# A fused attention and top-1 FFN layer: order of the first loads and of the value blocks, and the router's path rewritten

## The diff under test

The biases of q and k come as contiguous [128, 8] arrays in place of a strided read of [1024]; bk and bv get semaphores of their own; the other constants are issued after the loads of the second group, and the third group's loads wait for the second half of Wv. The value blocks of a group are made half by half of Wv (four token tiles with one half, then with the other), and VectorE evicts the first group's between its normalisations of the second. In the router, TensorE reads the last two y tiles itself and adds them to `ysum`'s sum in PSUM; the eight scores are spread to all 128 partitions by one matmul with a diagonal, and VectorE works out the index on all partitions and writes it as int32.

```diff
-    bq_d = nc.dram_tensor("bq", [D], F32, kind="ExternalInput")
-    bk_d = nc.dram_tensor("bk", [D], F32, kind="ExternalInput")
+    bq_d = nc.dram_tensor("bq", [128, 8], F32, kind="ExternalInput")
+    bk_d = nc.dram_tensor("bk", [128, 8], F32, kind="ExternalInput")
...
     iota_d = nc.dram_tensor("iotap", [128, 1], F32, kind="ExternalInput")
-    rowc_d = nc.dram_tensor("rowc", [1, 16], F32, kind="ExternalInput")
...
     iotap = sb("iotap_s", [128, 1], F32)
-    rowc = sb("rowc_s", [1, 16], F32)
-    dsc = sb("dsc", [128, 64], F32)
+    rowc = sb("rowc_s", [128, 16], F32)
+    ones8b = sb("ones8b", [128, 8], BF16)
+    ones8r = sb("ones8r", [8, 128], F32)
+    score = sb("score", [128, 16], F32)
...
-    N_CONST = 7
+    N_CONST = 4
 
...
         for s in range(4):
             load_x(0, s)
-        sp.dma_start(out=iotap[:], in_=iota_d[:, :]).then_inc(s_const, 16)
-        sp.dma_start(out=rowc[0:1, :], in_=rowc_d[:, :]).then_inc(s_const, 16)
-        sp.dma_start(out=bqc[:], in_=bq_d.rearrange("(c p) -> p c", p=128),
-                     allow_slow_non_contiguous=True).then_inc(s_const, 16)
-        sp.dma_start(out=bkc[:], in_=bk_d.rearrange("(c p) -> p c", p=128),
-                     allow_slow_non_contiguous=True).then_inc(s_const, 16)
-        sp.dma_start(out=eyef[:], in_=eyef_d[:, :]).then_inc(s_const, 16)
-        sp.dma_start(out=bvrep, in_=bvr_d[:, :]).then_inc(s_const, 16)
-        sp.dma_start(out=dsc[0:1, 40:48], in_=br_d[:, :]).then_inc(s_const, 16)
+        sp.dma_start(out=bkc[:], in_=bk_d[:, :]).then_inc(s_bk, 16)
+        sp.dma_start(out=bqc[:], in_=bq_d[:, :]).then_inc(s_const, 16)
         for s in range(4):
             transpose_xn(0, s)
         for s in range(4):
             load_x(1, s)
+        sp.dma_start(out=bvrep, in_=bvr_d[:, :]).then_inc(s_bv, 16)
+        sp.dma_start(out=eyef[:], in_=eyef_d[:, :]).then_inc(s_const, 16)
+        sp.dma_start(out=iotap[:], in_=iota_d[:, :]).then_inc(s_const, 16)
+        sp.dma_start(out=rowc[:, :], in_=rowc_d[:, :]).then_inc(s_const, 16)
+        for s in range(4):
+            transpose_xn(1, s)
+        sp.wait_ge(s_wv[1], 16)
+        for s in range(4):
+            load_x(2, s)
         sp.dma_start(out=bprep, in_=bpr_d[:, :]).then_inc(s_bp, 16)
         for s in range(4):
-            load_x(2, s)
-        for s in range(4):
-            transpose_xn(1, s)
             load_x(3, s)
         store_xnT(0)
         for n in range(NS):
@@ -351,7 +350,7 @@
                 sp.wait_ge(s_kq, 2 * NS)
             elif k == 1:
                 sp.wait_ge(s_c, 2 * NS)
-                sp.wait_ge(s_ys, NSUB)
+                sp.wait_ge(s_rpe, 1)
                 for r in range(2):
                     sp.wait_ge(s_at[r], 16 * NS // 2)
                 for r in range(3):
@@ -453,11 +452,12 @@
         act.wait_ge(s_ms, 1)
         for k in range(4):
             ln_rstd(k)
-        act.wait_ge(s_const, 16 * N_CONST)
+        act.wait_ge(s_bk, 16)
         for i in range(8):
             kqev(i)
         for k in range(4, 8):
             ln_rstd(k)
+        act.wait_ge(s_const, 16 * N_CONST)
         for n in range(2 * NS):
             exps(n)
             if n + 8 < 2 * NS:
...
@@ -469,9 +469,6 @@
                 ln_rstd(NSUB + (m - 12) // 2)
         for k in range((NS - 12) // 2, NSUB):
             ln_rstd(NSUB + k)
-
-        act.wait_ge(s_rdve, 5)
-        act.activation(ebf[0:1, :], dsc[0:1, 10:11], AF.Copy).then_inc(s_ract, 1)
 
         act.wait_ge(s_gb1, 16)
         for q in range(NU1 + 1):
...
 
         def vev(idx):
-            g, s, half = idx // 8, (idx % 8) // 2, idx % 2
+            g, s, half = idx // 8, idx % 4, (idx % 8) // 4
             dve.wait_ge(s_vp, idx + 1)
+            if idx == 0:
+                dve.wait_ge(s_bv, 16)
             if g >= 2:
                 dve.wait_ge(s_c, 8 * (g - 1))
...
                 xn_stats(0, s + 1)
             xn_apply(0, s)
+        for s in range(4):
+            xn_stats(1, s)
+        for s in range(4):
+            xn_apply(1, s)
+            vev(2 * s)
+            vev(2 * s + 1)
         dve.wait_ge(s_const, 16 * N_CONST)
-        xn_stats(1, 0)
-        for s in range(4):
-            if s < 3:
-                xn_stats(1, s + 1)
-            xn_apply(1, s)
-        for i in range(8):
-            vev(i)
         for n in range(NS):
             g, i = n // 8, n % 8
             if 1 <= n <= NS - 8:
...
 
         dve.wait_ge(s_wr, 16)
-        c_pad = mark(dve.memset(prod8[0:8, 1024:1032], 0.0))
-        dve.wait_ge(s_d, c_pad)
         dve.wait_ge(s_rpe, 1)
-        dve.tensor_tensor(prod8[0:8, 0:512], PC[0:8, 0:512], wr8_sb[0:8, 0:512], ALU.mult)
-        c = mark(dve.tensor_tensor(prod8[0:8, 512:1024], PC[0:8, 512:1024],
-                                   wr8_sb[0:8, 512:1024], ALU.mult))
+        c = mark(dve.scalar_tensor_tensor(prod8[0:8, 0:1024], PC[0:8, 0:1024], 1.0,
+                                          wr8_sb[0:8, 0:1024], ALU.mult, ALU.mult,
+                                          accum_out=score[0:8, 15:16]))
         dve.wait_ge(s_d, c)
-        dve.reduce_sum(prod8[0:8, 1024:1025], prod8[0:8, 0:1024], axis=AXX
-                       ).then_inc(s_rdve, 1)
+        dve.tensor_scalar(diag[:, :], eyef[0:8, 0:8], score[0:8, 15:16], 1.0 / SEQ, ALU.mult,
+                          ALU.mult).then_inc(s_rdve, 1)
         dve.wait_ge(s_rpe, 2)
-        c = mark(dve.tensor_copy(dsc[0:1, 32:40], PKQ[0:1, 0:8]))
+        c = mark(dve.tensor_tensor(score[:, 0:8], PKQ[:, 0:8], rowc[:, 8:16], ALU.add))
         dve.wait_ge(s_d, c)
-        c = mark(dve.tensor_scalar(dsc[0:1, 48:56], dsc[0:1, 32:40], 1.0 / SEQ, None,
+        c = mark(dve.reduce_max(score[:, 8:9], score[:, 0:8], axis=AXX))
+        dve.wait_ge(s_d, c)
+        c = mark(dve.tensor_scalar(score[:, 0:8], score[:, 0:8], score[:, 8:9], -8.0, ALU.is_ge,
                                    ALU.mult))
         dve.wait_ge(s_d, c)
-        c = mark(dve.tensor_tensor(dsc[0:1, 0:8], dsc[0:1, 48:56], dsc[0:1, 40:48], ALU.add))
+        c = mark(dve.tensor_tensor(score[:, 0:8], score[:, 0:8], rowc[:, 0:8], ALU.add))
         dve.wait_ge(s_d, c)
-        c = mark(dve.reduce_max(dsc[0:1, 8:9], dsc[0:1, 0:8], axis=AXX))
+        c = mark(dve.tensor_reduce(erep[:], score[:, 0:8], AXX, ALU.min))
         dve.wait_ge(s_d, c)
-        dve.tensor_scalar(dsc[0:1, 16:24], dsc[0:1, 0:8], dsc[0:1, 8:9], None, ALU.is_ge
-                          ).then_inc(s_rdve, 1)
-        dve.wait_ge(s_rdve, 2)
-        dve.tensor_scalar(dsc[0:1, 24:32], dsc[0:1, 16:24], -8.0, None, ALU.mult
-                          ).then_inc(s_rdve, 1)
-        dve.wait_ge(s_rdve, 3)
-        c = mark(dve.tensor_tensor(dsc[0:1, 16:24], dsc[0:1, 24:32], rowc[0:1, 0:8], ALU.add))
-        dve.wait_ge(s_d, c)
-        dve.tensor_reduce(dsc[0:1, 9:10], dsc[0:1, 16:24], AXX, ALU.min).then_inc(s_rdve, 1)
-        dve.wait_ge(s_rdve, 4)
-        dve.tensor_scalar(dsc[0:1, 10:11], dsc[0:1, 9:10], 0.0, None, ALU.add
-                          ).then_inc(s_rdve, 1)
-        dve.wait_ge(s_rpe, 3)
-        dve.tensor_copy(erep[:], PKQ[0:128, 0:1]).then_inc(s_rdve, 1)
-        dve.wait_ge(s_rdve, 6)
-        dve.tensor_scalar(idxf[:, 0:1], erep[:], 2048.0, None, ALU.mult)
-        c = mark(dve.tensor_scalar(idxf[:, 2:3], erep[:], 128.0, None, ALU.mult))
-        dve.wait_ge(s_d, c)
-        dve.tensor_tensor(idxf[:, 1:2], idxf[:, 0:1], iotap[:], ALU.add)
-        dve.tensor_tensor(idxf[:, 3:4], idxf[:, 2:3], iotap[:], ALU.add).then_inc(s_idx, 1)
+        dve.tensor_scalar(idxw[:], erep[:], 2048.0, iotap[:], ALU.mult, ALU.add
+                          ).then_inc(s_idx, 1)
+        dve.tensor_scalar(idxb1[:], erep[:], 128.0, iotap[:], ALU.mult, ALU.add
+                          ).then_inc(s_idx, 1)
+        dve.tensor_copy(idxb2[:], erep[:]).then_inc(s_idx, 1)
 
         for b in range(2):
             for s in range(4):
@@ -867,8 +851,8 @@
             i_m.then_inc(s_kq, 1)
 
         def v_mm(idx):
-            g, s, half = idx // 8, (idx % 8) // 2, idx % 2
-            if idx < 2:
+            g, s, half = idx // 8, idx % 4, (idx % 8) // 4
+            if idx in (0, 4):
                 pe.wait_ge(s_wv[half], 16)
...
             i_m.then_inc(s_vp, 1)
 
-        pe.wait_ge(s_const, 16 * N_CONST)
         for i in range(8):
             kq_mm(i)
         for i in range(8):
             v_mm(i)
         pe.wait_ge(s_pconst, 32)
-        pe.wait_ge(s_ms, 6)
+        pe.wait_ge(s_ms, 7)
         for n in range(NS):
             feat_k(n)
             kq_mm(n + 8)
@@ -981,17 +964,22 @@
             if m >= 10:
                 proj_mm(m - 10)
 
+        pe.wait_ge(s_const, 16 * N_CONST)
         pe.wait_ge(s_cev, 2 * NS)
-        pe.wait_ge(s_ys, NSUB)
+        pe.wait_ge(s_ys, NSUB - 2)
         for half in range(2):
-            i_m = pe.matmul(PC[0:8, half * 512:half * 512 + 512], ones8f[:, :],
```

(53 more changed lines are left out.)

## The program it belongs to

```python
x = x + attn(layernorm(x))
x = x + ffn(layernorm(x))

def attn(x):                       # H = 16 heads of 64, F = 256 features
    q, k, v = x @ Wq + bq, x @ Wk + bk, x @ Wv + bv      # by heads
    qp, kp = exp(q @ wq_feat), exp(k @ wk_feat)
    context = einsum('bnhf,bnhd->bhfd', kp, v)
    out = einsum('bnhf,bhfd,bnh->bnhd', qp, context, 1 / (qp . kp.sum(tokens) + 1e-6))
    return out @ Wproj + bproj

def ffn(y):
    scores = y.mean(tokens) @ Wr + br                    # 8 experts, one choice a sequence
    e = argmax(scores)
    return relu(y @ W1[e] + b1[e]) @ W2[e] + b2[e]       # 1024 -> 4096 -> 1024
```

## Baseline

| | us |
|---|---|
| timed runs | 2929.57, 3366.34, 3370.03 |
| median of them | 3366.34 |
| profiled execution, its own time | 2907.42 |
| span in the profile (slowest core) | 2905.8 |
| PE busy | 2723.1 (94%) |
| DVE busy | 1441.8 (50%) |
| ACT busy | 1052.8 (36%) |
| POOL busy | 486.4 (17%) |

### Profiler output for the unedited kernel

The page is one execution under the profiler, slowest core; times in us unless marked ns, Lnnn a source line. Parts: engine busy times, 40 slices in busy tenths (PEclk is TensorE's granted clock), DMA queues, the critical chain, the costliest instruction groups (busy, mean ns, idle before and its releaser), DMA issues.

```text
span 2905.8 us, 49798 instructions; the slowest of 8 cores (2889.0 to 2905.8 us)
## 1 busy us (share of the span) xinstructions
PE 2723.1 (94%) x16588; PEld 1267.4 (44%) x16902; DVE 1441.8 (50%) x2584; ACT 1052.8 (36%) x1538; POOL 486.4 (17%) x241
## 2 busy tenths in 40 slices
PE   3999999999999999835999999999979999999999
PEld 1444444454444444412444444444434444444444
DVE  2444444424777776743655455545643333333333
ACT  1555666566555555412444444444400000000000
POOL 0000000101455555521000000000121111111111
PEclk9999999999999999967999999999999999999999
DMA  9666544415778877797323432343855555555553
GB/s 196 165 140 142 118 108 115 113 58 119 204 201 200 200 202 192 190 134 135 113 92 116 116 116 89 116 117 99 194 164 174 174 174 174 174 174 175 174 174 129
DMA packets 353434, 432.91 MB, mean 149 GB/s; under 512 B 215180, under 2 KB 285212, under 8 KB 340900
## 3 DMA queue, kind: packets, MB, share of 16 engines
q1 hardware_dynamic: 332660, 370.31, 47.5%
q0 software_dynamic: 11312, 25.84, 5.8%
q10 hardware_dynamic: 9216, 33.56, 2.8%
HBM read 236.84 MB, written 167.77 MB: 139 GB/s over the span
## 4 chain that ended last, share of the span: by engine, by line
PE 88%; DMA 4%; SPq 4%; DVE 2%; issue 2%; ACT 0%; POOL 0%; DVEq 0%; ACTq 0%; POOLq 0%
PE pf L1037 23%; PE pf L999 20%; PE pkq L865 15%; PE pvp L880 7%; PE pvp L952 7%; DMA hscr<-arena 3%; PE pf L892 2%; SPq L363 2%; PE pf L904 2%; PE pc L920 2%; PE pc L935 2%; PE pvp L1037 2%; PE pkq L1037 2%; PE pvp L999 2%; PE pkq L999 2%
## 5 line engine op out<-in xcount | busy, mean ns | idle before, releaser
L999 PE MATMUL pf<-arena 128*128 128x512 bf16 x3010 | 687.2, 381 | 71.2 <-DVE arena L709 31.8
L1037 PE MATMUL pf<-arena 128*128 128x512 bf16 x3010 | 667.0, 380 | 19.2 <-DVE arena L753 12.1
L450 ACT ACTIVATE arena<-pf 128x1024 bf16<-128x1024 f32 x512 | 496.2, 1021 | 447.2 <-PE pf L892 230.5
L999 PEld LDWEIGHTS pf<-arena 128*128 128x128 bf16 x3072 | 301.3, 98 | 436.3 <-issue 79.5
L865 PE MATMUL pkq<-arena 128*128 128x512 bf16 x1899 | 458.1, 380 | 9.9 <-issue 7.7
L1037 PEld LDWEIGHTS pf<-arena 128*128 128x128 bf16 x3072 | 300.8, 98 | 380.6 <-issue 19.9
L814 DVE SCALAR_TENSOR_TENSOR arena<-pf,arena 128x512 f32<-128x512 f32 x192 | 132.8, 692 | 430.2 <-PE pf L1037 418.2
L733 DVE SCALAR_TENSOR_TENSOR arena<-pf,arena 128x512 bf16<-128x512 f32 x256 | 176.8, 691 | 276.4 <-ACT arena L503 152.2
L865 PEld LDWEIGHTS pkq<-arena 128*128 128x128 bf16 x1984 | 173.7, 98 | 253.8 <-issue 78.0
L1146 POOL TENSOR_TENSOR arena<-arena 128x1024 f32<-128x1024 f32 x64 | 149.6, 2359 | 609.1 <-DMA arena<-x1scr 609.1
L1100 POOL TENSOR_TENSOR arena<-arena 128x1024 f32<-128x1024 f32 x64 | 150.4, 2352 | 603.8 <-DMA arena<-x 603.8
(11 more groups left out here) (105 smaller groups left out, 2187.8 us busy)
## 6 DMA issues: line engine op xcount, KB each, us to landing
arena<-x SPq DMA_DIRECT2D x128, 512.0 KB, 5.9
hscr<-arena SPq DMA_DIRECT2D x128, 512.0 KB, 2.9
arena<-hscr SPq DMA_DIRECT2D x64, 1024.0 KB, 6.4
x1scr<-arena SPq DMA_DIRECT2D x64, 512.0 KB, 4.4
arena<-x1scr SPq DMA_DIRECT2D x32, 1024.0 KB, 9.4
out<-arena ACTq DMA_DIRECT2D x64, 512.0 KB, 4.3
xtscr<-arena SPq DMA_DIRECT2D x16, 1024.0 KB, 7.9
arena<-xtscr SPq DMA_DIRECT2D x16, 1024.0 KB, 7.2
```

Source lines behind the costliest of these rows:

```text
L450: act.activation(kp[n % 2][par], PF[:, par * 1024:par * 1024 + 1024], AF.Exp).then_inc(s_exp, 1)
L999: i_m = pe.matmul(bank, wt[:, dc, :], mv[:, dc, :], start=(first and dc == 0), stop=(dc == 3), skip_group_check=True)
L1037: i_m = pe.matmul(bank, wt[:, i, :], mv[:, i, :], start=(first and i == 0), stop=(i == 15), skip_group_check=True)
```

## Forecast, written ahead of the run

The prediction took TensorE, busy 94% of the span, as the bound except at the start and the passage to the FFN. Terms 7 + 1 + 3 = 11 us gave 2915 us, between 2888 and 2932.

## On the chip

The edit cost 0.61% of the run time.

Over twenty timed runs each, the kernel takes 2931.51 us (median) after the change and 2919.27 us before; the ratio is 1.0061, with a 95% interval of 1.0044 to 1.0079. The change makes the kernel some 18 us (0.0061 x 2919.27) slower. Some executions of every kernel are slow, most of them with the cores of one die at a lower granted clock, and all ratios, and all means over several executions, are taken without them. The profiled execution after takes 2924.25 us.

The account below looks back on a forecast made before the run.

Parts of the forecast that it names:

- Start: Kernel's start: contiguous biases let transposes issue 9 us sooner, 7 us of it kept; interleaved evictions give net 1 us.
- the 1 us put on it: First values: evictions remove a 1.77 us wait, second group's keys may lose a microsecond or two; net 1 us.
- the sum of 8: Start's two terms together: 7 us from earlier transposes and 1 us from interleaved evictions.
- the term of 7: Start: transposes of x can begin 9 us sooner but share DMA engines with the weights; 7 us gained.
- Router: Passage to the FFN: about half of twelve small steps go, first gather about 5 us sooner, 3 us kept.
- The step that failed: Passage to the FFN: SyncE's queue bounds TensorE's second wait and does not depend on the router; 3 us kept.
- The way to the other side: Passage: gathers meeting y's transposes lengthen SyncE's 53.86 us by as much as was won; 2935 us, no separate chance given.
- the likeliest case: Whole kernel: 11 us gained, 2915 us; chance 0.95 of a time within 2%.
- the range: Whole kernel's time after the change: between 2888 and 2932 us.

Follow-up runs that it names:

- the three kernels with a gap of 5 us: Against the kernel before: whole change, 1.0061; router's path alone changed, 1.0117; whole change with y's second load behind six stores of h, 0.9902.

## Review

### Why the prediction was wrong

**Start: right in mechanism, the terms mis-sized.** It was said that contiguous biases would let the first transposes be issued 9 us sooner, of which 7 us would reach the end, and 1 us more come from the order of the evictions. They were issued 8.7 us sooner in the mean of the cores (10.3 us for 18.9), but they took longer to land beside the loads of the weights (median 16.8 us for 12.0 on the slowest core), and the first matmul came only 3.5 us sooner (42.7 for 46.2). The rest of the start was worth more than the 1 us put on it: the first load of the transposed y, whose place in the queue closes attention, came 6.2 us sooner (mean 1240.4 for 1246.6). Whether that is the undone wait between the values, the order of the evictions or that of the loads, no run separates. With the start alone changed the kernel took 0.9981 of the time before (0.9962 to 1.0000), about 5 us of the 8 forecast, while the average core gained 9.7 us. That the sum of 8 lies between the two is in part luck, since the term of 7 measured 3.5 and the rest came from what had been put at 1.

**Router: the path was shortened even more than was said.** The forecast was a first gather of W1 5 us sooner by the router's steps; they gave 8.5 us. The gather came 14.7 us sooner in the mean of the cores (1245.6 for 1260.3), the other 6.2 from the start, and was issued 5.2 us after y's first transposed load in place of 13.7.

**The step that failed** is the one behind it: that SyncE's queue "does not depend on the router", so that 3 of the 5 us would be kept. The queue does depend on it. In place of 3 us won, the router's path alone cost the slowest core some 34 us (0.0117 x 2926.89, the median of before in that series) and the average core 15 us (2913.4 for 2898.4). SyncE issues two transposed loads of y there, and how long it is held by them goes by what other transfers run beside them. With the gathers of W1 issued 14 us behind the first load the hold was 40.4 us in the mean of eight cores and 66 us at most; issued 5 us behind it, it was 74.8 us and 91 us at most; with the same change and the gathers held until both loads had landed, 19.8 us and 22 at most. The first store of h stands behind them in that queue, VectorE has three buffers for h, and TensorE stops when they are full.

**This is the main cause of the slowdown:** the earlier gather meets the transposed loads of y. Shown by the parts: with the router's part alone the kernel took 1.0117 times the time before (1.0055 to 1.0179); with the whole change and one wait more, that keeps the gathers back until y's first load has landed, 0.9976 (0.9926 to 1.0026); until both have landed, 0.9945 (0.9925 to 0.9965). The last is faster than before with the gather issued at about the old time (mean 1262.1 for 1260.3), so that it isn't the gather's instant that counts but what runs beside it. TensorE stops twice in this passage, first for W1 and the first y, then for a free buffer of h. With the second load of y moved behind six stores of h the kernel took 0.9902 (0.9868 to 0.9936), and the second stop was 5 to 9 us over the cores in place of 17 to 56. That it is SyncE's queue which carries this stop, and not bandwidth, is read from the timelines after the change: on all eight cores the first store of h goes out 0.55 us after SyncE is free of the second load.

**What the sum also left out was the metric.** It was worked out on one core, and the slowest of eight is what is timed. After the change the spans of an execution lie 57 us apart in the mean (18 executions), and in two series of the kernel before 39 and 24 us. In the profiled execution the gathers went through on some cores, and TensorE went on after some 21 us; on two others a gather took over 40 us to land. The average core lost some 6 to 11 us against the kernel before (2904.9 us over 18 executions, for 2898.4 and 2894.4), the slowest 18.

The way to the other side was named in the prediction, gathers that meet y's transposes and lengthen SyncE's hold, with 2935 us; 2931.51 us was measured. The mechanism was right, the nearness of the times is luck: the forecast of 2915 us after a gain of 11 starts from 2926 us, 7 us above the 2919.27 measured before, so the way to the other side stood for 9 us lost where 18 were. It had also been left out of the likeliest case and of the range, and the rows that bore on it were at hand: the same two loads took SyncE from 19 to 66 us on the eight cores of the kernel before, with the same bytes.

### What to carry to other kernels

When an engine's path is shortened so that its transfers start sooner, ask what is in the DMA engines at the new time, and look at the same stretch on all cores, the neighbour's too: a spread like 19 to 66 us for the same loads was here the sign that they already collided, and the slowest core paid. Where a queue issues long transposed loads and then stores that free buffers, put the stores first (0.9902 here), or keep other transfers back until the loads have landed: with that wait added the same change took 0.9945 of the time before, without it 1.0061.

### What the runs showed of the hardware

Two things go with longer transposed loads, and the cores show them apart. The DMA view of core 3 after the change, the fastest, over 25 us in which both loads and gathers are under way (queue 1 is that of SyncE, queue 0 that of the gathers: packets, MB, and the time of the packets as a share of the 16 engines' time; these times can overlap):

```profile
DMA packets 2689, 5.26 MB, mean 211 GB/s; under 512 B 1489, under 2 KB 1489, under 8 KB 2688
...
q0 software_dynamic: 1344, 4.91, 96.9%
q1 hardware_dynamic: 1344, 0.34, 10.0%
```

Both queues moved 1344 packets. The Trainium skill, "DMA: Bandwidth & Descriptors", section "Queues, rings and completion order", says that each engine goes round the queues that have work, a packet at a time; this trace agrees. But a packet of the transposed loads carries about 256 bytes (0.34 MB in 1344), one of the gathers about 3.7 KB (4.91 MB), so equal turns leave the loads about a fourteenth of the gathers' bytes. On the cores where the gathers went through (1, 3 and 7), the gathers' packets made up 73% of the hold, and the rest of it is 16.7 to 18.2 us, about what the hold was with no gathers beside it (18 to 22 us). There a packet of the loads took 23 to 26 ns, as long as on the cores whose loads ran alone (21 to 25 ns). So, by this estimate, turns alone make the holds of 62 to 69 us of these three cores.

The other five cores had holds of 69 to 91 us, and their packets of the loads took 57 to 92 ns. The traffic in GB/s of cores 2 and 3 of the same execution, from 1241 to 1333 us of each core's own time in 40 slices:

```profile
GB/s 126 77 212 122 165 123 96 41 39 74 152 139 139 139 92 46 54 53 60 48 31 25 27 27 27 27 24 288 138 131 189 203 153 200 195 184 181 195 196 83
GB/s 149 290 126 282 198 121 141 154 200 210 213 214 210 206 208 210 211 213 212 210 212 212 211 217 284 283 290 295 186 7 7 222 6 0 204 28 0 228 0 65
```

Core 2 falls to 24 to 31 GB/s for 16 us, with its engines shown as busy, while core 3 stands at 211 GB/s or more. Cores 0 and 6 fall likewise, and cores 1 and 7 beside them stand at 194 GB/s or more. Core 4 has about 50 GB/s for 16 us, with core 5 at 62 to 109, and core 5 falls to some 27 GB/s when core 4 has recovered. (The cores' times are each counted from its own start, so the stretches match only roughly.) In the profiled executions of the three kernels with a gap of 5 us, one core of a pair (0 and 1, 2 and 3, and so on) has a first stop 12 us or more longer than the other in 11 of 12 pairs. So the longest holds go with a neighbour that moves its own bytes at that time. That one causes the other was read from these rows and not tried. What the two cores share, and which of them loses, stays open.
